# A depthwise-separable block on eight cores: output bias as a spare column of tile 0's products, and a new order of the first products

## The chip, the cores and the metric

The kernel runs on the eight cores of one Trainium2 chip (trn2), one image of the batch on each, with no traffic between cores. The time is the device time of the slowest core in microseconds; smaller is better.

## The reference

Per image x of 256 channels x 80 x 80, in fp32:

```python
h = (x - bn_mean) * (bn_gamma * rsqrt(bn_var + 1e-5)) + bn_beta
h = irfft2(rfft2(h, norm="ortho") * (alpha_real + 1j * alpha_imag), norm="ortho")   # per channel
res2 = h
y = gelu(dwconv3(conv1x1(h, pi_w, pi_b), dw_w, dw_b))
y = conv1x1(y, fpw_w, fpw_b)                    # 256 -> 256
y = gelu(conv1x1(y, ffn1_w, ffn1_b))            # 256 -> 512
y = conv1x1(y, ffn2_w, ffn2_b)                  # 512 -> 256
h = conv1x1(y, po_w, po_b) + res2
out = conv1x1(h, post_w, post_b) + x
```

The constant that the output carries is post @ (po @ ffn2_b + po_b) + post_b. This bias is what the change is about.

## The kernel before

The filter with a complex alpha is real gain times x plus an imaginary gain times a fixed Toeplitz transform along each row (z). The image is cut into 14 tiles of rows: 4, twelve times 6, 4 (320, 480 ... 480, 320 pixels). Channels lie on the partitions in two halves (KC = 2). Weights are folded at the start: w1 = ffn1 @ fpw (`make_w1`), p = post @ po (`make_p`), w2 = p @ ffn2 (`make_w2`), with their biases b1 (`make_b1`, two halves of the sum) and b_out (`make_b_out`). To keep fp32 accuracy each large product runs as three passes of fp32r parts: high x high, high x low, low x high (`products`, L325). The high part is a rounding copy on ScalarE, the low part a subtraction on VectorE.

For each tile t:

- SyncE loads x (`load_x`) and xw, the transposed input of the transform (`load_xw`).
- TensorE: `z_stage` (L338, products of 80 or 120 columns). ScalarE: `affine` (L529, gain and shift of x). VectorE: `res2` (L744, adds the scaled z). ScalarE `res_high` (L541) and VectorE `res_low` (L754) split the result into res_h and res_l, one slot of six per tile.
- TensorE `t1_stage` (pi). ScalarE `take_t1` (L552): copies to t1_sb and starts the accumulator with the middle tap. VectorE `taps` (L777): the eight other taps for both halves. ScalarE `gelu1` with the high part g1_h, VectorE `split_g1` with the low part g_l (L796).
- TensorE `w1_stage` (four output chunks), ScalarE `gelu2` (L581, two halves, each with its high part), VectorE `split_g2` (L799).
- TensorE `post_stage` (L393, post times the residual, started in out_ps) and `w2_stage` added in the same banks. ScalarE `take_out` (L597) adds b_out on the way to xres_sb, GpSimd adds x by a DMA that accumulates, SyncE stores. The last two tiles are added on VectorE instead (`add_out`, L807).

The order on every engine is written out by hand at the end of each engine's program (TensorE L471 to L516, ScalarE L630 to L680, VectorE L825 to L896), and engines meet by counting semaphores. Each engine runs its list in order, so an instruction that waits holds up all behind it. Tiles 0 to 6 are interleaved with the folding of the weights by hand; from tile 7 on a loop runs with w1 and post four tiles behind.

At the start TensorE runs five products with zeros (`WARM_UP`, L472), the halves of w1 and b1 in turn, and z of tiles 0 and 1. b_out is made by 8 one-column products (L409 to L417) into out_ps[0] after w1_stage(0), read by VectorE (`take_b_out`, L822) and waited for by `post_stage(0)` and `take_out(0)`. pi's high copy is VectorE's (`split_pi`, L723). The weights raw_w2 (post, po, ffn2), p and pi lie in the rows of t1_sb that tile 7 and later use (L139 to L142); GpSimd clears the borders of these rows when the weights have been used (L905 to L910).

Of the kernel before, what the change touches and what calls it, by code (L numbers as in the profile page):

```python
# [21 lines left out]
C, H, W = 256, 80, 80  # L22
# [14 lines left out]
WARM_UP = 5  # L37
# [14 lines left out]
ADD_BY_DMA = TILES - 2  # L52
EPS = 1e-5
# [35 lines left out]
def conv_block_program(nc, x, xw, vec, toep, raw_pi, raw_w1, raw_w2, out):  # L89
# [15 lines left out]
    with ctx:  # L105
# [36 lines left out]
        r_p, r_pi = views(late_rows[1][:, 0:2 * KC * C], [(KC, C), (KC, C)])  # L142
# [22 lines left out]
        b_out_ps = out_ps[0][:, 0:2 * KC]  # L165
# [21 lines left out]
        b_out_made, b_out_taken = sem("b_out_made"), sem("b_out_taken")  # L187
# [134 lines left out]
        def _(pe):  # L322
# [70 lines left out]
            def post_stage(t):  # L393
                if not exists(t):
                    return
                if t == 0:
                    pe.wait_ge(post_split, 2)
                    pe.wait_ge(w2_split, 2)
                    pe.wait_ge(b_out_taken, 1)
                for c in range(KC):  # L400
                    if t - 1 < ADD_BY_DMA:
                        wait_for(pe, out_taken, t - 1, KC, 1 + c)
                    else:
                        pe.wait_ge(out_added, KC * (t - 1 - ADD_BY_DMA) + 1 + c)
                    mov = [[m[:, t % RES_SLOTS, k, 0:npx(t)] for m in (res_h, res_l)] for k in range(KC)]
                    products(out_ps[c][:, 0:npx(t)], [chunk(post_hl, k, c) for k in range(KC)], mov, True, False)


            def make_b_out():  # L409
                pe.wait_ge(p_copied, 1)  # L410
                pe.wait_ge(w2_split, 1)
                for o in range(KC):
                    for i, (w, b) in enumerate(((r_p, "ffn2_b"), (r_post, "po_b"))):
                        for q in range(KC):
                            last = mm(b_out_ps[:, 2 * o:2 * o + 1], w[:, q, o * 128:(o + 1) * 128], v(b, q),  # L415
                                      start=(i == 0 and q == 0), stop=(i == 1 and q == KC - 1))
                last.then_inc(b_out_made, 1)  # L417
# [74 lines left out]
            make_b_out()  # L492
# [27 lines left out]
        def _(act):  # L520
# [113 lines left out]
            copy_w1(1)  # L634
            affine(0)
# [15 lines left out]
            gelu2(0, 1)  # L651
            res_high(3)
# [31 lines left out]
        def _(dve):  # L684
# [137 lines left out]
            def take_b_out():  # L822
                add_bias(b_out, b_out_ps, vv("post_b"), b_out_made, 1, b_out_taken)
# [76 lines left out]
        def _(pool):  # L900
# [72 lines left out]
```

## Time and profile before

| | us |
|---|---|
| median of 3 runs | 262.44 |
| lowest and highest | 261.45 and 290.68 |
| the profiled execution | 262.17 |
| its span (slowest core, 7) | 260.4 |
| spans of the eight cores | 258.1 to 260.4 |

The span runs from the first to the last instruction of a core; the time of an execution holds something more around it. Engines are named PE (TensorE, with PEld for its weight loads), DVE (VectorE), ACT (ScalarE), POOL (GpSimd) and SP (SyncE). In a row in order of time stand the start, the length to the end of the last one, the engine, the line, the operation, output and inputs, their shape and how many; the ends of pipelined instructions overlap the next start a little. Square brackets give how long the engine had idled before and what ended it. "PEclk" is the granted TensorE clock as a share of 2.4 GHz.

### The profile page before, as it was taken

How to read it: one execution, taken by the hardware profiler on the slowest of the kernel's cores; microseconds unless marked ns; L12 is line 12 of the kernel's file. 1: busy time of each engine (PE TensorE's matmuls, PEld its weight loads, DVE VectorE, ACT ScalarE, POOL GpSimd, SP SyncE). 2: the span in 40 equal slices, each digit the busy share in tenths (PEclk: the TensorE clock that was granted, in tenths of full speed). 3: DMA queues.
4: the chain of work that ended last, by engine and by line, in shares of the span. 5: the costliest groups of instructions: out<-in, count | busy, mean ns of one | idle time of the engine just before them, and what ended most of it. 6: DMA issues, size and time to landing. Idle time of an engine off the chain costs nothing.

```text
span 260.4 us, 3629 instructions; the slowest of 8 cores (258.1 to 260.4 us)
## 1 busy us (share of the span) xinstructions
PE 255.3 (98%) x1306; PEld 224.6 (86%) x1306; DVE 221.9 (85%) x341; ACT 176.3 (68%) x260; POOL 16.1 (6%) x21
## 2 busy tenths in 40 slices
PE   7989999999999999999999999999999999999995
PEld 5789999998888988888889888888898888888895
DVE  2467999999999999979799799797996999978332
ACT  4357998879649677597595785976857575656450
POOL 1000000002100100101001001010010010101000
PEclk9959999999999999999999999999999999999999
DMA  6999453221657363480762614106024042244421
GB/s 142 286 337 303 161 155 116 45 83 14 158 121 190 50 147 115 76 202 32 151 160 43 158 51 79 76 0 150 3 37 114 0 78 77 48 117 111 127 105 50
DMA packets 14520, 29.07 MB, mean 112 GB/s; under 512 B 1167, under 2 KB 12295, under 8 KB 14375
## 3 DMA queue, kind: packets, MB, share of 16 engines
q1 hardware_dynamic: 10960, 22.97, 29.5%
q0 software_dynamic: 3264, 5.74, 13.6%
q8 instruction: 10, 0.16, 0.3%
q10 hardware_dynamic: 279, 0.14, 0.2%
q14 instruction: 7, 0.06, 0.1%
HBM read 22.29 MB, written 6.55 MB: 111 GB/s over the span
## 4 chain that ended last, share of the span: by engine, by line
PE 98%; DVE 0%; issue 0%; POOL 0%; POOLq 0%
PE out_ps L330 40%; PE f_ps L330 28%; PE t_ps L330 13%; PE z_ps L350 10%; PE t_ps L473 2%; PE out_ps L438 2%; PE out_ps L465 1%; PE f_ps L455 1%; PE out_ps L415 1%; PE t_ps L446 1%; DVE x_sb L752 0%; DVE xres_sb L814 0%; POOL t_sb L901 0%; POOLq L966 0%
## 5 line engine op out<-in xcount | busy, mean ns | idle before, releaser
L789 DVE SCALAR_TENSOR_TENSOR acc_sb<-t_sb,vecs,acc_sb 128x480 f32<-128x480 f32 (+1 forms) x224 | 139.8, 691 | 1.4 <-ACT acc_sb L565 1.4
L591 ACT ACTIVATE g_sb<-f_ps,b 128x480 f32<-128x480 f32 (+1 forms) x56 | 35.7, 639 | 37.3 <-PE f_ps L330 37.2
L803 DVE TENSOR_TENSOR g_l<-g_sb,g_h 128x960 fp32r<-128x960 f32 (+1 forms) x28 | 31.1, 1110 | 18.2 <-ACT g_h L595 18.2
L330 PE MATMUL f_ps<-g_h,w_h 128*128 128x480 f32 (+1 forms) x112 | 42.3, 378 | 0.2 <-issue 0.2
L330 PE MATMUL f_ps<-g_h,w_l 128*128 128x480 f32 (+1 forms) x112 | 41.4, 370 | 0.0
L330 PE MATMUL out_ps<-g_l,w_h 128*128 128x480 f32 (+1 forms) x112 | 41.4, 369 | 0.0
L330 PE MATMUL out_ps<-g_h,w_l 128*128 128x480 f32 (+1 forms) x112 | 41.3, 369 | 0.0
L330 PE MATMUL f_ps<-g_l,w_h 128*128 128x480 f32 (+1 forms) x112 | 41.3, 369 | 0.0
L330 PE MATMUL out_ps<-g_h,w_h 128*128 128x480 f32 (+1 forms) x112 | 41.2, 368 | 0.0
L350 PEld LDWEIGHTS z_ps<-toep_sb,xw_sb 120*128 120x128 f32 (+1 forms) x224 | 28.8, 201 | 1.6 <-DMA xw_sb<-in_xw 0.9
L350 PE MATMUL z_ps<-toep_sb,xw_sb 120*128 120x120 f32 (+1 forms) x224 | 29.4, 286 | 0.7 <-DVE x_sb L752 0.7
L605 ACT ACTIVATE xres_sb<-out_ps,b_out 128x480 f32<-128x480 f32 (+1 forms) x24 | 15.5, 651 | 18.7 <-PE out_ps L330 18.7
L595 ACT ACTIVATE g_h<-g_sb 128x960 fp32r<-128x960 f32 (+1 forms) x28 | 27.1, 969 | 0.9
L913 POOL DMA_DIRECT2D xres_sb<-in_x x12 | 14.6, 1214 | 184.9 <-ACT xres_sb L605 184.9
L330 PEld LDWEIGHTS f_ps<-g_h,w_h 128*128 128x128 f32 x112 | 21.1, 188 | 3.3 <-issue 0.5
L330 PEld LDWEIGHTS out_ps<-g_h,w_h 128*128 128x128 f32 x112 | 21.0, 188 | 3.2 <-issue 0.4
L330 PEld LDWEIGHTS out_ps<-g_h,w_l 128*128 128x128 f32 x112 | 21.0, 188 | 2.8
L330 PEld LDWEIGHTS f_ps<-g_l,w_h 128*128 128x128 f32 x112 | 21.0, 188 | 2.7
L330 PEld LDWEIGHTS out_ps<-g_l,w_h 128*128 128x128 f32 x112 | 21.0, 188 | 2.7
L330 PEld LDWEIGHTS f_ps<-g_h,w_l 128*128 128x128 f32 x112 | 21.0, 188 | 2.5
L563 ACT ACTIVATE t_sb<-t_ps,vecs 128x480 f32<-128x480 f32 (+1 forms) x26 | 17.0, 653 | 7.4 <-PE t_ps L330 7.4
L330 PE MATMUL out_ps<-res_h,post_l 128*128 128x480 f32 (+1 forms) x56 | 20.7, 370 | 0.0
(78 smaller groups left out, 354.2 us busy)
## 6 DMA issues: line engine op xcount, KB each, us to landing
xw_sb<-in_xw SPq DMA_DIRECT2D x12, 512.0 KB, 6.4
x_sb<-in_x SPq DMA_DIRECT2D x12, 480.0 KB, 7.3
out<-xres_sb SPq DMA_DIRECT2D x12, 480.0 KB, 3.1
xres_sb<-in_x POOLq DMA_DIRECT2D x11, 480.0 KB, 6.0
t_sb<-in_raw_w SPq DMA_DIRECT2D x1, 1024.0 KB, 12.5
xw_sb<-in_xw SPq DMA_DIRECT2D x2, 320.0 KB, 6.3
x_sb<-in_x SPq DMA_DIRECT2D x2, 320.0 KB, 7.1
g_sb<-in_raw_w SPq DMA_DIRECT2D x2, 256.0 KB, 3.9
```

The source lines that it names most:

```text
L330: ins = mm(dst, stat[i][a], mov[i][b], start=(first and i == 0 and p == 0), stop=(last and i == n - 1 and p == len(PASSES) - 1))
L350: last = mm(z[:, 1 - e, g * rows * HW:(g + 1) * rows * HW], xw_sb[0:rows * HW, t % XW_SLOTS, 2 * g + e, c * 128:(c + 1) * 128], toep_sb[0: ...
L415: last = mm(b_out_ps[:, 2 * o:2 * o + 1], w[:, q, o * 128:(o + 1) * 128], v(b, q), start=(i == 0 and q == 0), stop=(i == 1 and q == KC - 1))
L438: last = mm(out_ps[k], r_fpw[:, q, k * 128:(k + 1) * 128], r_ffn1[:, q, :], start=(q == 0), stop=(q == KC - 1))
L473: mm(t1_ps[0][:, 0:256], zeros[:, 0:128], zeros[:, 0:256], start=True, stop=True)
L563: activation(t1_rows([t], k), image_rows(src), ACT.Identity, bias=v("pi_b", k)).then_inc(t1_taken, 1)
L591: activation(g2_sb[:, c, 0:npx(t)], f1_ps[c % 2][:, 0:npx(t)], ACT.Gelu, bias=b1[:, c:c + 1]).then_inc(gelu2_done, 1)
L595: activation(g2_h[:, two, 0:npx(t)], g2_sb[:, two, 0:npx(t)], ACT.Copy).then_inc(g2_h_done, 1)
L605: activation(xres_sb[:, t % 2, k, 0:npx(t)], out_ps[k][:, 0:npx(t)], ACT.Identity, bias=b_out[:, k:k + 1]).then_inc(out_taken, 1)
L789: stt(a, t1_rows(tiles, k, dh, dw), tap_w(dh, dw, k), a, ALU.mult, ALU.add) \
L803: tt(g2_l[:, two, 0:npx(t)], g2_sb[:, two, 0:npx(t)], g2_h[:, two, 0:npx(t)].bitcast(f32), ALU.subtract).then_inc(g2_l_done, 1)
L913: pool.dma_start(xres_sb[:, t % 2, :, 0:npx(t)], rows_of(x, t), accum_op=ALU.add) \
```

## The change

1. b_out is no longer made by products of its own. GpSimd writes ffn2_b, which lies as two columns over 128 partitions, to DRAM as one row (256 pieces of 4 bytes), and then spreads that row over all partitions. VectorE multiplies po by it (`multiply_po`, two operations of 256 columns, after `split_post`), ScalarE sums along the rows (`bias_dot`, with accum_out) and writes the sum plus po_b as high part in two spare columns behind tile 0's pixels of res_h; VectorE writes the low part (`bias_low`) to res_l. `post_stage(0)` runs over 322 columns instead of 320. Before taking tile 0's output, `take_out(0)` adds post_b to the spare column and keeps it as b_out.
2. On TensorE z of tile 0 stands ahead of the second half of b1, with one product of zeros between them, and four instead of five stand at the start. VectorE takes b1 (`take_b1`) after res_low(0) instead of before res2(0).
3. The high copy of pi moves from VectorE to ScalarE (`copy_pi`, ahead of `affine(0)`).

The core of the diff:

```diff
-WARM_UP = 5
+WARM_UP, FILL = 4, 1
...
+BIAS_COLUMNS = 2
...
-        b_out_ps = out_ps[0][:, 0:2 * KC]
+        b_out_ps = [ps[:, npx(0):npx(0) + 1] for ps in out_ps]
...
-                    pe.wait_ge(b_out_taken, 1)
+                    pe.wait_ge(bias_h_done, KC)
+                    pe.wait_ge(bias_l_done, KC)
+                columns = npx(t) + (BIAS_COLUMNS if t == 0 else 0)
...
-            def make_b_out():
-                pe.wait_ge(p_copied, 1)
-                pe.wait_ge(w2_split, 1)
-                for o in range(KC):
-                    for i, (w, b) in enumerate(((r_p, "ffn2_b"), (r_post, "po_b"))):
-                        for q in range(KC):
-                            last = mm(b_out_ps[:, 2 * o:2 * o + 1], w[:, q, o * 128:(o + 1) * 128], v(b, q),
-                                      start=(i == 0 and q == 0), stop=(i == 1 and q == KC - 1))
-                last.then_inc(b_out_made, 1)
...
+            keep_warm(WARM_UP)
             make_w1(0)
             make_b1(0)
             make_w1(1)
+            z_stage(0)
+            keep_warm(FILL)
             make_b1(1)
-            z_stage(0)
             z_stage(1)
...
-            make_b_out()
...
-                if t == 0:
-                    act.wait_ge(b_out_taken, 1)
...
+                    if t == 0:
+                        activation(b_out[:, k:k + 1], b_out_ps[k], ACT.Identity, bias=v("post_b", k)) \
+                            .then_inc(b_out_taken, 1)
+                        act.wait_ge(b_out_taken, k + 1)
...
+            def copy_pi():
+                act.wait_ge(pi_loaded, 16)
+                activation(pi_hl[0][:, :, :], r_pi, ACT.Copy).then_inc(pi_split, 1)
...
+            def bias_dot():
+                act.wait_ge(po_multiplied, 1)
+                for q in range(KC):
+                    activation(po_ffn2[:, q, :], po_ffn2[:, q, :], ACT.Identity, accum_out=po_dot[:, q:q + 1]) \
+                        .then_inc(po_dotted, 1)
+                for q in range(KC):
+                    act.wait_ge(po_dotted, q + 1)
+                    activation(res_h[:, 0, q, npx(0):npx(0) + BIAS_COLUMNS],
+                               po_dot[:, q:q + 1].to_broadcast([128, BIAS_COLUMNS]), ACT.Identity,
+                               bias=v("po_b", q)).then_inc(bias_h_done, 1)
...
+            copy_pi()
             affine(0)
...
             gelu2(0, 1)
+            bias_dot()
             res_high(3)
...
+            def multiply_po():
+                dve.wait_ge(raw2_loaded, 16)
+                dve.wait_ge(row_spread, 16)
+                for q in range(KC):
+                    last = tt(po_ffn2[:, q, :], r_po[:, q, :], ffn2_b_all, ALU.mult)
+                last.then_inc(po_multiplied, 1)
...
             split_post()
+            multiply_po()
             taps(1, 2, 3)
             res2(3)
-            take_b_out()
             taps(1, 3, 4)
             res_low(3)
+            bias_low()
...
+            pool.dma_start(ffn2_b_row.rearrange("o (k p) -> o k p", k=KC),
+                           vec[:, at:at + KC].rearrange("p (o k) -> o k p", o=1),
+                           allow_slow_non_contiguous=True).then_inc(row_loaded, 16)
+            pool.wait_ge(row_loaded, 16)
+            pool.wait_ge(raw2_loaded, 16)
+            pool.dma_start(ffn2_b_all, ffn2_b_row[0].partition_broadcast(128)).then_inc(row_spread, 16)
```

TensorE's order at the start of its program, before the change (L473 the zeros, L438 w1, L446 b1, L350 z of tiles 0 and 1; the number of columns is the last one):

```order
L473 MATMUL t_ps<-t_sb 128x256 x5
L438 MATMUL out_ps<-g_sb 128x512 x2
L446 MATMUL t_ps<-vecs,g_sb 128x1 x4
L438 MATMUL out_ps<-g_sb 128x512 x2
L446 MATMUL t_ps<-vecs,g_sb 128x1 x4
L350 MATMUL z_ps<-toep_sb,xw_sb 128x80 x8
L350 MATMUL z_ps<-toep_sb,xw_sb 128x120 x8
```

and with it (L471 the zeros, L436 w1, L444 b1, L357 z):

```order
L471 MATMUL t_ps<-t_sb 128x256 x4
L436 MATMUL out_ps<-g_sb 128x512 x2
L444 MATMUL t_ps<-vecs,g_sb 128x1 x4
L436 MATMUL out_ps<-g_sb 128x512 x2
L357 MATMUL z_ps<-toep_sb,xw_sb 128x80 x8
L471 MATMUL t_ps<-t_sb 128x256
L444 MATMUL t_ps<-vecs,g_sb 128x1 x4
L357 MATMUL z_ps<-toep_sb,xw_sb 128x120 x8
```

The four products of b1's second half have moved behind z of tile 0, with a product of zeros ahead of them.

VectorE's order from post's split (L768) to the second tap after res_low(3) (L761), before the change:

```order
L768 TENSOR_TENSOR post_l<-t_sb,post_h 128x512
L789 SCALAR_TENSOR_TENSOR acc_sb<-t_sb,vecs,acc_sb 128x480 x2
L752 SCALAR_TENSOR_TENSOR x_sb<-z_ps,bn,x_sb 128x480 x2
L740 TENSOR_TENSOR b_out<-out_ps,vecs 128x2
L789 SCALAR_TENSOR_TENSOR acc_sb<-t_sb,vecs,acc_sb 128x480 x2
L761 TENSOR_TENSOR res_l<-x_sb,res_h 128x960
L789 SCALAR_TENSOR_TENSOR acc_sb<-t_sb,vecs,acc_sb 128x480 x2
```

and with it (L788 post's split, L847 po times the bias row, L855 the low part of the bias):

```order
L788 TENSOR_TENSOR post_l<-t_sb,post_h 128x512
L847 TENSOR_TENSOR t_sb<-t_sb 128x256 x2
L809 SCALAR_TENSOR_TENSOR acc_sb<-t_sb,vecs,acc_sb 128x480 x2
L772 SCALAR_TENSOR_TENSOR x_sb<-z_ps,bn,x_sb 128x480 x2
L809 SCALAR_TENSOR_TENSOR acc_sb<-t_sb,vecs,acc_sb 128x480 x2
L781 TENSOR_TENSOR res_l<-x_sb,res_h 128x960
L855 SCALAR_TENSOR_TENSOR res_l<-po_dot,vecs,res_h 128x2 x2
L809 SCALAR_TENSOR_TENSOR acc_sb<-t_sb,vecs,acc_sb 128x480 x2
```

Two operations of 256 columns stand ahead of res2(3) (L752, now L772), take_b_out (L740) is gone, and two small ones stand behind res_low(3).

On ScalarE the four operations of bias_dot stand between gelu2(0, 1) and res_high(3).

## Rows read from the trace of the kernel before

**Rows 1.** The page: busy us (share of the span) xinstructions.

```profile
PE 255.3 (98%) x1306; PEld 224.6 (86%) x1306; DVE 221.9 (85%) x341; ACT 176.3 (68%) x260; POOL 16.1 (6%) x21
```

**Rows 2.** Spans of three cores and their mean granted clock.

```profile
core 2: 259.5 us, clock 0.993
core 3: 258.1 us, clock 1.000
...
core 7: 260.4 us, clock 0.985
```

**Rows 3.** Cores 3, 7: stretch, busy us (x) by engine, PEclk, DMA share.

```profile
14.20:20.40 6.20, 6.20 (x45) 5.95 (x45) 4.85 (x10) 5.51 (x11) 0.00 (x0) 1.00 0.98 317
...
14.20:20.40 6.20, 6.19 (x26) 6.20 (x27) 3.92 (x7) 4.22 (x8) 0.00 (x0) 0.50 0.99 318
```

**Rows 4.** TensorE: start us, us, what [idle before <-until]; core 7, then 3.

```profile
10.23 0.59 PE L438 MATMUL out_ps<-g_sb 128*128 128x512 f32 x1
10.66 0.95 PE L446 MATMUL t_ps<-vecs,g_sb 128*128 128x1 f32 x8
11.47 1.99 PE L350 MATMUL z_ps<-toep_sb,xw_sb 80*128 80x80 f32 x16
...
14.21 3.74 PE L350 MATMUL z_ps<-toep_sb,xw_sb 120*128 120x120 f32 x16 [0.74 <-DVE x_sb L752]
...
13.95 2.02 PE L350 MATMUL z_ps<-toep_sb,xw_sb 120*128 120x120 f32 x16 [0.74 <-DVE x_sb L752]
```

**Rows 5.** ScalarE on x (L537), then VectorE on taps (L789): cores 3, 2, 7.

```profile
15.07 1.47 ACT L537 ACTIVATE x_sb<-x_sb,bn 128x480 f32<-128x480 f32 x2 [0.31 <-DMA x_sb<-in_x]
...
16.46 1.46 ACT L537 ACTIVATE x_sb<-x_sb,bn 128x480 f32<-128x480 f32 x2 [1.24 <-DMA x_sb<-in_x]
...
15.00 1.47 ACT L537 ACTIVATE x_sb<-x_sb,bn 128x480 f32<-128x480 f32 x2
...
19.82 7.03 DVE L789 SCALAR_TENSOR_TENSOR acc_sb<-t_sb,vecs,acc_sb 128x320 f32<-128x320 f32 x15 [0.38 <-ACT acc_sb L565]
...
21.27 7.03 DVE L789 SCALAR_TENSOR_TENSOR acc_sb<-t_sb,vecs,acc_sb 128x320 f32<-128x320 f32 x15 [0.38 <-ACT acc_sb L565]
...
22.07 7.03 DVE L789 SCALAR_TENSOR_TENSOR acc_sb<-t_sb,vecs,acc_sb 128x320 f32<-128x320 f32 x15 [0.79 <-ACT acc_sb L565]
```

**Rows 6.** Two stretches of core 7; PE, PEld, DVE, ACT, POOL busy.

```profile
31.40:49.00 17.60, 17.60 (x118) 16.77 (x118) 17.60 (x28) 15.62 (x26) 0.46 (x2) 1.00 0.42 117
49.00:69.60 20.60, 20.56 (x113) 17.95 (x111) 20.60 (x30) 16.13 (x24) 1.33 (x1) 1.00 0.25 60
```

**Rows 7.** Core 7 in time near 69.7 us: VectorE, then TensorE.

```profile
68.45 1.16 DVE L796 TENSOR_TENSOR g_l<-acc_sb,g_h 128x960 fp32r<-128x960 f32 x1
...
69.71 0.46 PE L330 MATMUL f_ps<-g_h,w_h 128*128 128x480 f32 x1 [0.15 <-issue]
```

**Rows 8.** Core 7, TensorE in time: b_out's products (L415).

```profile
35.94 1.84 PE L415 MATMUL out_ps<-vecs,t_sb 128*128 128x1 f32 x16
```

**Rows 9.** Core 7, VectorE in time, 35.9 to 42 us.

```profile
35.97 0.69 DVE L768 TENSOR_TENSOR post_l<-t_sb,post_h 128x512 fp32r<-128x512 f32 x1
36.58 1.34 DVE L789 SCALAR_TENSOR_TENSOR acc_sb<-t_sb,vecs,acc_sb 128x480 f32<-128x480 f32 x2
...
39.08 0.15 DVE L740 TENSOR_TENSOR b_out<-out_ps,vecs 128x2 f32<-128x2 f32 x1
...
40.41 1.16 DVE L761 TENSOR_TENSOR res_l<-x_sb,res_h 128x960 fp32r<-128x960 f32 x1
```

**Rows 10.** Core 7, ScalarE in time, 38 to 41 us.

```profile
38.28 0.74 ACT L595 ACTIVATE g_h<-g_sb 128x640 fp32r<-128x640 f32 x1
39.20 1.01 ACT L548 ACTIVATE res_h<-x_sb 128x960 fp32r<-128x960 f32 x1 [0.18 <-DVE x_sb L752]
```

**Rows 11.** The page's DMA queues: packets, MB, share of 16 engines.

```profile
q0 software_dynamic: 3264, 5.74, 13.6%
...
q10 hardware_dynamic: 279, 0.14, 0.2%
```

More of the change, by code:

```diff
@@ L141, in conv_block_program @@
         r_post, r_po, r_ffn2 = views(raw2, [(KC, C), (KC, C), (KC, E2)])
-        r_p, r_pi = views(late_rows[1][:, 0:2 * KC * C], [(KC, C), (KC, C)])
+        r_p, r_pi, po_ffn2 = views(late_rows[1][:, 0:3 * KC * C], [(KC, C), (KC, C), (KC, C)])
+        ffn2_b_all = late_rows[1][:, 3 * KC * C:3 * KC * C + C]
+        ffn2_b_row = nc.dram_tensor("ffn2_b_row", (1, C), f32, kind="Internal").ap()
+        po_dot = sb("po_dot", [128, KC])
         acc_sb = sb("acc_sb", [128, 2, KC, PAIR_PX])
@@ L186, in conv_block_program @@
         b1_made, b1_taken = sem("b1_made"), sem("b1_taken")
-        b_out_made, b_out_taken = sem("b_out_made"), sem("b_out_taken")
+        b_out_taken = sem("b_out_taken")
+        row_loaded, row_spread = sem("row_loaded"), sem("row_spread")
+        po_multiplied, po_dotted = sem("po_multiplied"), sem("po_dotted")
+        bias_h_done, bias_l_done = sem("bias_h_done"), sem("bias_l_done")
         w1_copied, p_copied, w2_copied = sem("w1_copied"), sem("p_copied"), sem("w2_copied")
@@ L404, in post_stage @@
                         pe.wait_ge(out_added, KC * (t - 1 - ADD_BY_DMA) + 1 + c)
-                    mov = [[m[:, t % RES_SLOTS, k, 0:npx(t)] for m in (res_h, res_l)] for k in range(KC)]
-                    products(out_ps[c][:, 0:npx(t)], [chunk(post_hl, k, c) for k in range(KC)], mov, True, False)
-            def make_b_out():
-                pe.wait_ge(p_copied, 1)
-                pe.wait_ge(w2_split, 1)
-                for o in range(KC):
-                    for i, (w, b) in enumerate(((r_p, "ffn2_b"), (r_post, "po_b"))):
-                        for q in range(KC):
-                            last = mm(b_out_ps[:, 2 * o:2 * o + 1], w[:, q, o * 128:(o + 1) * 128], v(b, q),
-                                      start=(i == 0 and q == 0), stop=(i == 1 and q == KC - 1))
-                last.then_inc(b_out_made, 1)
+                    mov = [[m[:, t % RES_SLOTS, k, 0:columns] for m in (res_h, res_l)] for k in range(KC)]
+                    products(out_ps[c][:, 0:columns], [chunk(post_hl, k, c) for k in range(KC)], mov, True, False)
             def w2_stage(t):
@@ L468, in make_w2, with keep_warm @@
                 last.then_inc(w2_made, 1)
+            def keep_warm(n):
+                for _ in range(n):
+                    mm(t1_ps[0][:, 0:256], zeros[:, 0:128], zeros[:, 0:256], start=True, stop=True)
             pe.wait_ge(zeros_set, 1)
-            for _ in range(WARM_UP):
-                mm(t1_ps[0][:, 0:256], zeros[:, 0:128], zeros[:, 0:256], start=True, stop=True)
+            keep_warm(WARM_UP)
             make_w1(0)
@@ L724, in split_pi @@
                 dve.wait_ge(pi_loaded, 16)
-                copy(pi_hl[0][:, :, :], r_pi[:, :, :]).then_inc(pi_split, 1)
                 dve.wait_ge(pi_split, 1)
@@ L810, in add_out @@
                 dve.wait_ge(xres_loaded[t % 2], 16)
+                dve.wait_ge(b_out_taken, KC)
                 for k in range(KC):
@@ L820, in take_b1, with bias_low @@
                 add_bias(b1, b1_part(1), b1[:, :], b1_made, KC, b1_taken)
-            def take_b_out():
-                add_bias(b_out, b_out_ps, vv("post_b"), b_out_made, 1, b_out_taken)
+            def multiply_po():
[4 more added lines that the diff above has]
+                last.then_inc(po_multiplied, 1)
+            def bias_low():
+                for q in range(KC):
+                    dve.wait_ge(po_dotted, q + 1)
+                    dve.wait_ge(bias_h_done, q + 1)
+                    h = res_h[:, 0, q, npx(0):npx(0) + BIAS_COLUMNS].bitcast(f32)
+                    stt(res_l[:, 0, q, npx(0):npx(0) + BIAS_COLUMNS],
+                        po_dot[:, q:q + 1].to_broadcast([128, BIAS_COLUMNS]), v("po_b", q), h,
+                        ALU.add, ALU.subtract).then_inc(bias_l_done, 1)
             dve.wait_ge(vecs_loaded, 16)
@@ L829, in _ @@
             split_pi()
-            take_b1()
             res2(0)
             res_low(0)
+            take_b1()
             res2(1)
@@ L904, in _ @@
             nc.gpsimd.memset(t1_sb[:, :, 0:1, :], 0.0).then_inc(pads_zeroed, 1)
+            at = VEC["ffn2_b"]
+            pool.dma_start(ffn2_b_row.rearrange("o (k p) -> o k p", k=KC),
[4 more added lines that the diff above has]
+            pool.dma_start(ffn2_b_all, ffn2_b_row[0].partition_broadcast(128)).then_inc(row_spread, 16)
             pool.wait_ge(w2_made, 2)
-            pool.wait_ge(b_out_made, 1)
+            pool.wait_ge(po_dotted, KC)
             pool.wait_ge(pi_split, 2)
```

## The prediction

> **What bounds the kernel now.** I read the page's totals first, then the cores, then the waits and the order in time of the first 75 us. TensorE is busy for 98% of the span [rows 1]. That invites a simple sum: work taken from TensorE is time won. The spans of the cores [rows 2] already say that something else matters: core 3 needs 258.1 us, core 2 259.5, core 7 260.4, with the same work.
>
> Three things are to be seen. First, the clock. From 14.2 to 20.4 us core 7 was granted 0.50 (1.2 GHz), core 3 1.00 (2.4 GHz) [rows 3]. Ahead of the fall core 7 had run one-column products (b1) and 80-column products (z of tile 0) and then idled 0.74 us for res2(0), before z of tile 1; core 3 idled as long and kept the clock [rows 4].
>
> Second, the landing of x of tile 1. ScalarE's affine(1) waits for it in core 3 (starts 15.07) and core 2 (16.46), in core 7 it does not (15.00) [rows 5]. From affine(1) hang res2(1), res_high(1), take_t1(0) and VectorE's taps of tile 0. Their long row starts at 19.82 in core 3, 4.75 us after affine(1), and at 21.27 in core 2, 4.81 after, so core 2, with its mean clock of 0.993, lost almost nothing by the clock. In core 7 it starts at 22.07, where 15.00 + 4.75 would be 19.75: this 2.3 us is the difference between the spans of cores 7 and 3 [rows 2, 5].
>
> Third, and the heart of this case: from there on VectorE is full. In 31.4 to 49.0 and 49.0 to 69.6 us it is busy 17.60 of 17.60 and 20.60 of 20.60 us, beside 17.60 and 20.56 of TensorE [rows 6]. The two run at one pace and meet at the low half of tile 2's first gelu (g_l, L796): it ends at 68.45 + 1.16 = 69.61, and w1_stage(2) starts at 69.71 after 0.15 us idle [rows 7]. TensorE comes there only some 0.15 us ahead of VectorE. What TensorE saves before 69.7 us is waited away there; what VectorE gets more before it moves the end in full.
>
> **The change part by part.** (1) b_out's products go: 16 records, 1.84 us of TensorE [rows 8], of which 0.1 overlaps the next, so 1.7. Tile 0's post products get 2 columns more, 12 of them, under 0.02 together. That is worth 1.7 if TensorE sets the pace and 0 by rows 6 and 7. I take 0. What is late next: z of tile 4 could start 1.7 us earlier, but it wants res2(3), which VectorE comes to later than before, by (2).
>
> (2) VectorE gets two products of 128x256 (multiply_po) ahead of two taps and res2(3). split_post, 512 wide, takes 0.69 and res_low, 960 wide, 1.16 [rows 9]: 1.05 ns a column, 0.42 for 256; the next starts 0.08 before an end (36.58 after 35.97 + 0.69), so 0.34 each, 0.7 for both. take_b_out goes (0.15, less that overlap: 0.07) [rows 9], and two two-column operations come (bias_low), of its kind and length: 0.15 to 0.4 by how much they wait, I take 0.25. The wait for the spread row I take at nothing: it is asked for as soon as raw_w2 has landed, which split_post, make_p and make_w2 also read, and is needed only at 36.6; were it late, VectorE would stand and every microsecond would count in full.
>
> (3) ScalarE gets bias_dot between gelu2(0,1) and res_high(3). Its 640-wide copy takes 0.74, the 960-wide one 1.01 [rows 10]: 256 columns by that slope 0.42, two 0.8. What writing out a sum along the row adds is in no row: 0 to another small operation of 0.15 each; I take 0.1 each. Two two-column copies at 0.15 and a wait of like length make 0.4. Together 1.4, bounds 1.1 and 2.2. ScalarE is free near 39.0 and waits 0.18 there for res2(3) [rows 10]. Now res_high(3) starts near 40.3 and ends near 41.3, where VectorE is ready for res_low(3) at 40.41 + 0.7 - 0.07 = 41.04 [rows 9]. VectorE waits 0.2 (bounds 0 and 0.9). Queued behind it are the rest of tile 1's taps and g_l of tiles 0 to 2, and TensorE's t1_stage(3) waits for the same res_low(3).
> The sum for VectorE: 0.7 - 0.07 + 0.25 + 0.2 = 1.1 us, bounds 0.8 and 1.9; all of it later at 69.7 and at the end.
>
> (4) take_out(0) gets two one-column operations with a wait each, 0.3 to 0.8 us of ScalarE, ahead of take_t1(4) and gelu1(2). ScalarE is busy 16.13 of 20.60 us there [rows 6]. I take 0; with the cover gone, 0.8.
>
> (5) The front. z of tile 0 moves ahead of half of b1, one of five warm-up products goes from the start to between them, and the copy of pi (a 512-wide one, by the slope above 0.64 us on ScalarE) goes from VectorE to ScalarE ahead of affine(0). At worst it delays affine(0) by that, which core 2 covers, since it waits for x of tile 1 until 16.46. In core 7's times [rows 4] b1's half takes 11.47 - 10.66 = 0.81, and the filling product, two records of 256 columns, as much as one of 512: 10.66 - 10.23 = 0.43. z of tile 0, 1.99, starts at 10.66 and ends at 12.65; z of tile 1 then starts at 12.65 + 0.43 + 0.81 = 13.9 at the latest, instead of 14.21, and without an idle. I take it that the clock then holds. Core 7's chain is bound by x instead: 19.75 for 22.07, 2.3 us less (the other bound is 0: the clock falls nonetheless). Core 2 gains nothing.
>
> (6) POOL issues the turning of the bias row: 256 pieces of 4 bytes where the DMA engines are busy nearly all the time (0.98 in [rows 3]). Queue 10's small packets took 0.2% of 16 x 260.4 us for 279, 30 ns each; queue 0's 2 KB ones 13.6% for 3264, 174 ns [rows 11]. Sixteen on each engine are 0.5 to 2.8 us by which x of tile 1 may land later. I take 0.5, since these are small, and 0 as the bound below, if they fall into gaps.
>
> By the Trainium skill (DMA: Bandwidth & Descriptors, Specifications) a transfer under 512 bytes is carried out as a read-modify-write. No row here shows one of 4 bytes; by that rule part 6 leans towards its upper end.
>
> **The sum.** The slowest core is then core 2: 259.5 + 1.1 (2, 3) + 0.5 (6) = 261.1 us; core 7 has 260.4 - 2.3 + 1.1 + 0.5 = 259.7. The profiled execution took 262.17, which is 1.77 around its span of 260.4, so **262.9 us**. It lies 0.3 under the median of the runs (262.44). The forecast is thus no change that a measurement of this kernel tells: it tells about 2%, 5.2 us.
>
> **The rivals.** A, the clock falls all the same on some core. For it: the one-column products now stand right before z of tile 1. Against it: no idle. Core 7 then has 260.4 + 1.1 = 261.5, or 0.5 more with (6): 263.3 to 263.8 us.
> B, TensorE's saving counts. For it: 98% busy, and a meeting within 0.15 us. Against it: a VectorE without a gap. With VectorE's additions hidden, core 2 gives 259.5 - 1.7 = 257.8, so 259.6 us.
> C, the 4-byte pieces cost their upper end: 262.9 + 2.3 = 265.2 us. For it: nothing like them is in the trace. Against it: queue 10.
> D, the slow side: four warm-up products, an idle until the weights land, and the full clock comes late. Place: the 8 records of w1, 0.43 each at full clock and twice that at half, 3.4 us, and z of tile 0, at most what tile 1's lost, 3.74 - 2.02 = 1.7 us [rows 4]; the wait for x covers about 0.7. 262.9 + 4.4 = 267.3 us. It passes 2% at 267.7, that is with a fall of the clock behind it. Against it: in all rows of before warm-up and w1 follow closely, and a gap of a few tenths is short beside 0.74, which core 3 survived.
>
> **How the numbers follow.** Forecast 0.50, A 0.20, B 0.13, C 0.12, D 0.05. The range takes in the forecast with its bounds, A and C, up to 265.2, and part of the way to B, from 260.6; B's and D's own times are left out, 0.18. No case reaches 257.2 by itself: faster 0.02. Slower takes D and more: 0.03.
>
> **What would show it.** Right: clock 1.00 on every core from 13 to 21 us; no idle ahead of z of tile 1; waits of TensorE between 36 and 70 us of about 1.7 + 1.1 = 2.8 us; bias_dot near 1.4 us; the way from the taps' long row to the end of tile 2's g_l longer by 1.1 us (in core 7 now 69.61 - 22.07 = 47.54). Wrong: that way as before or shorter with TensorE busy through; affine(1) later by 1 us or more; a stretch at 0.50.

## The result, and the profile after

The changed kernel takes 288.72 us (median of 6 runs, 287.82 to 296.32), the kernel before, run beside it, 262.24 us. The ratio is 1.102 [1.100, 1.105]: slower by 10%, where the prediction said 262.9 us, 0.2% over the kernel before's 262.44, with 265.2 as its upper end. It missed by 26 us. One execution of the six on either side (296.32 and 290.68 us) fell into a slower state of the chip, which the kernel before shows too: medians here are over all runs, ratios leave such runs out.

The page of the changed kernel, its row of busy times, stands against [rows 1]:

```profile
PE 257.5 (89%) x1290; PEld 224.9 (78%) x1290; DVE 222.7 (77%) x343; ACT 178.3 (62%) x269; POOL 17.7 (6%) x23
```

The profiled execution took 291.2 us, and its span is 289.4 us for 260.4, but no engine has much more to do: TensorE is busy 2.2 us longer with 16 records fewer, VectorE 0.8, ScalarE 2.0. So the time is in waits. The 40 slices of the page, each 7.2 us, say where:

```profile
PE   8400099997999999999999999999999999999996
...
PEclk9955557999999999999999999999999999999999
DMA  7959579932321665463616545050412306052531
GB/s 153 30 20 96 21 243 304 238 104 88 111 72 14 147 136 142 72 207 53 168 57 137 142 68 159 7 133 0 78 60 34 102 0 136 4 121 83 136 116 45
```

TensorE stands still in the third, fourth and fifth slice, and the clock goes down with it. What released it is in the waits, here those of core 0, the slowest (engine and line, what it waited for, us in total, times, longest):

```profile
POOL t_sb L946 <- DMA t_sb<-in_raw_w: 44.6, 1, 44.6
...
PE z_ps L357 <- DMA xw_sb<-in_xw: 25.2, 1, 25.2
ACT pi_h L617 <- DMA t_sb<-in_raw_pi: 25.0, 1, 25.0
```

Three loads from DRAM, issued on SP's queue in the first 7 us, land late. The issues of the same core from 0 to 45 us (KB each, us from issue to landing) put them beside the new transfer:

```profile
t_sb<-in_raw_w SPq DMA_DIRECT2D x1, 1024.0 KB, 39.9
...
xw_sb<-in_xw SPq DMA_DIRECT2D x1, 320.0 KB, 33.2
x_sb<-in_x SPq DMA_DIRECT2D x1, 320.0 KB, 35.9
...
t_sb<-in_raw_pi SPq DMA_DIRECT2D x1, 256.0 KB, 33.2
...
ffn_b_row<-in_vec POOLq DMA_DIRECT2D x1, 1.0 KB, 34.4
```

The turning of the bias row (`ffn_b_row<-in_vec`, 256 pieces of 4 bytes, 1 KB in all) needs 34.4 us from its issue at 1.6. What SP's queue issued from 2.6 us on lands with it or after it: xw and pi at about the same time (36), x of tile 0 3 us later, raw_w2 some 11 us later. The four loads of raw_w1, issued by 2.1 us, landed after 3.7 and 4.9 us (medians of two each). The cores differ, and their spans follow the row: it needed 34.4 and 31.5 us in cores 0 and 1 (spans 289.4 and 288.7), 21.9 to 28.6 in the other six (280.0 to 284.1). And yet the DMA engines show little of it. Core 0 by stretches (us, then busy us of PE, PEld, DVE, ACT and POOL, the granted clock, the time that the DMA packets took as a share of 16 engines, which can pass 1 as packets overlap, GB/s):

```profile
8.00:12.00 4.00, 2.40 (x8) 1.01 (x7) 1.25 (x2) 1.19 (x2) 0.00 (x0) 1.00 0.95 22
12.00:26.00 14.00, 0.00 (x0) 0.00 (x0) 0.14 (x1) 0.00 (x0) 0.00 (x0) 0.55 0.62 47
26.00:36.00 10.00, 0.09 (x1) 0.12 (x1) 0.00 (x0) 0.00 (x0) 0.00 (x0) 0.50 1.17 37
```

Between 8 and 36 us the DMA engines are counted as busy for 0.62 to 1.17 and move 22 to 47 GB/s, where the kernel before moves some 317 at a share of 0.98 [rows 3]. A DMA engine counted as busy need thus not be moving much: read the share together with the GB/s.

The rest of the loss can be followed through four instructions of core 0: z of tile 0, affine(1), the taps' long row, and then tile 2's g_l (start, us, engine and line, in brackets the idle time before and what ended it; from four cuts of the order in time):

```profile
35.91 1.97 PE L357 MATMUL z_ps<-toep_sb,xw_sb 80*128 80x80 f32 x8 [25.20 <-DMA xw_sb<-in_xw]
```
```profile
42.29 0.79 ACT L538 ACTIVATE x_sb<-x_sb,bn 128x480 f32<-128x480 f32 x1 [0.46 <-DMA x_sb<-in_x]
```
```profile
49.43 1.01 DVE L809 SCALAR_TENSOR_TENSOR acc_sb<-t_sb,vecs,acc_sb 128x320 f32<-128x320 f32 x2 [0.47 <-ACT acc_sb L566]
```
```profile
96.81 1.16 DVE L816 TENSOR_TENSOR g_l<-acc_sb,g_h 128x960 fp32r<-128x960 f32 x1
```

The cut gives 8 of the 16 records of tile 0's z in 1.97 us, where before all 16 took 1.99 [rows 4]: 1.2 GHz, after the long idle. The long row of taps starts at 49.43 instead of 22.07 in core 7 before [rows 5]: 27.4 us. From there to the end of tile 2's g_l it is 48.54 us for 47.54 before: 1.0. From that end to the end of the span it is 289.4 - 97.97 = 191.4, and was 260.4 - 69.61 = 190.8: 0.6. The three add up to the 29.0 us between the two spans. The second is the term that the prediction worked out; the first is its part 6, which it took at 0.5, with the low clock that follows the wait; the third it does not have.

### The profile page after: what moved, and what is told of

It is laid out like the page before. It is cut to its first block, busy times and chain, and to the rows that moved or that the text cites. A ratio compares the mean times of both kernels' runs of the same rounds, so it can differ in the third digit from the quotient of the medians.

```text
span 289.4 us, 3614 instructions; the slowest of 8 cores (280.0 to 289.4 us)
## 1 busy us (share of the span) xinstructions
PE 257.5 (89%) x1290; PEld 224.9 (78%) x1290; DVE 222.7 (77%) x343; ACT 178.3 (62%) x269; POOL 17.7 (6%) x23
## 4 chain that ended last, share of the span: by engine, by line
PE 80%; DMA 11%; ACT 3%; DVE 2%; issue 1%; SPq 1%; DVEq 0%
PE out_ps L337 35%; PE f_ps L337 25%; DMA xw_sb<-in_xw 11%; PE t_ps L337 10%; PE z_ps L357 9%; DVE acc_sb L809 2%; PE out_ps L463 1%; ACT x_sb L538 1%; PE f_ps L453 1%; PE t_ps L444 1%; ACT g_h L596 1%; ACT g_sb L592 0%; PE t_ps L471 0%; ACT res_h L549 0%; SPq L286 0%
## 5 line engine op out<-in xcount | busy, mean ns | idle before, releaser
L357 PE MATMUL z_ps<-toep_sb,xw_sb 120*128 120x120 f32 (+1 forms) x224 | 31.1, 297 | 26.3 <-DMA xw_sb<-in_xw 25.2
L357 PEld LDWEIGHTS z_ps<-toep_sb,xw_sb 120*128 120x128 f32 (+1 forms) x224 | 30.4, 212 | 28.3 <-issue 27.7
L772 DVE SCALAR_TENSOR_TENSOR x_sb<-z_ps,bn,x_sb 128x480 f32<-128x480 f32 (+1 forms) x28 | 18.4, 694 | 4.9 <-ACT x_sb L538 2.5
L538 ACT ACTIVATE x_sb<-x_sb,bn 128x480 f32<-128x480 f32 (+1 forms) x28 | 19.8, 760 | 3.1 <-DMA x_sb<-in_x 3.1
```

Source lines behind the costliest of these rows:

```text
L357: last = mm(z[:, 1 - e, g * rows * HW:(g + 1) * rows * HW], xw_sb[0:rows * HW, t % XW_SLOTS, 2 * g + e, c * 128:(c + 1) * 128], toep_sb[0: ...
L538: activation(a, a, ACT.Identity, bias=bn_col(shift_x, k), scale=bn_col(gain_x, k)).then_inc(affine_done, 1)
L772: stt(y, z, bn_col(gain_z, k), y, ALU.mult, ALU.add).then_inc(res2_done, 1)
```

## The experiments

Each kernel ran on one chip beside the kernel before; its ratio to that one is given, so that kernels run on different chips can be compared. The five kernels named pieces_ are single runs without an interval; the runs of the kernel before beside them spread over 1.2 us or less, and most of the differences read from them are of many microseconds.

### Who costs 26 us

Two kernels take the row's DMA apart from all the rest. **before_row** is the kernel before with nothing but that DMA, whose row nobody reads:

```diff
+        ffn2_b_row = nc.dram_tensor("ffn2_b_row", (1, C), f32, kind="Internal").ap()
...
+            pool.dma_start(ffn2_b_row.rearrange("o (k p) -> o k p", k=KC),
+                           vec[:, at:at + KC].rearrange("p (o k) -> o k p", o=1),
+                           allow_slow_non_contiguous=True).then_inc(row_loaded, 16)
+            pool.wait_ge(row_loaded, 16)
```

> The kernel before, with nothing added but the DMA that writes ffn2_b as one row to DRAM in 256 pieces of 4 bytes, issued by GpSimd at the start; nobody reads the row. Theory P (the pieces hold up SyncE's transfers of xw, pi, x and raw_w2 behind them): about 286 to 291 us, with x of tile 0 landing some 20 to 28 us later than in the kernel before. Rival Q (GpSimd's later broadcast, the waits on it or the new order of the first products hold up the start): 262 to 263 us.

**row_input** is the changed kernel without it: the row comes in as an input, and all other parts of the change stay.

```diff
-            pool.dma_start(ffn2_b_row.rearrange("o (k p) -> o k p", k=KC),
-                           vec[:, at:at + KC].rearrange("p (o k) -> o k p", o=1),
-                           allow_slow_non_contiguous=True).then_inc(row_loaded, 16)
-            pool.wait_ge(row_loaded, 16)
...
+        "ffn2_b_row": a["ffn2_b"].reshape(1, -1),
```

> The changed kernel with the row ffn2_b given as an input of its own, so that the 256 pieces of 4 bytes are gone and only the broadcast over the partitions is left. Theory P: the 26 us are gone. What is left of the change then shows: by the prediction without its part 6, 262.4 us (VectorE sets the pace up to tile 2, 1.1 us more, the clock held). If TensorE's saving counts: 259.6 us. If the rest of the change (Q) holds up the start: over 280 us.

Measured: before_row 287.98 us, ratio 1.090 [1.085, 1.096]; row_input 263.19 us, 1.0047 [1.0029, 1.0066]. By the ratio, which rests on two runs of before_row, the DMA alone brings 23.7 us (22.3 to 25.0), by the medians 25.8; the whole rest of the change brings 1.2. The change as a whole brings 26.8 (26.2 to 27.4), so the two nearly close it; up to 2 us are left, and the row's landing, which differs from core to core by more than that, can hold them. In before_row's core 0 it lands after 25.9 us, in the eight cores after 23.7 to 30.0:

```profile
ffn_b_row<-in_vec POOLq DMA_DIRECT2D x1, 1.0 KB, 25.9
```

So part 6 it is. What about it is slow? It is issued by GpSimd, it reads scattered words, it has 256 pieces, it writes 4 bytes at a time, and these lie side by side. Five kernels, all of them the kernel before with a transfer that nobody reads, change one of these each. Their edits are shown against before_row; where only lines with a plus stand, they replace its dma_start, and a call may be cut after the lines that differ.

**pieces_hw** issues the same transfer from ScalarE, whose queue the page lists as hardware_dynamic where GpSimd's is software_dynamic, and **pieces_sbuf** reads as many 4-byte pieces from DRAM but writes them to SBUF:

```diff
-            pool.dma_start(ffn2_b_row.rearrange("o (k p) -> o k p", k=KC),
+            act.dma_start(ffn2_b_row.rearrange("o (k p) -> o k p", k=KC),
```
```diff
+            for k in range(KC):
+                pool.dma_start(row_sb[:, k:k + 1], vec[:, at + k:at + k + 1],
+                               allow_slow_non_contiguous=True).then_inc(row_loaded, 16)
```

> before_row with the 256 pieces of 4 bytes issued on ScalarE's queue behind toep instead of GpSimd's. If the pieces themselves are slow, whoever issues them: 280 to 290 us and over 20 us to landing. If it is GpSimd's queue (descriptors written by software): 262 to 265 us, landing in under 8 us.

> The kernel before with two DMAs of GpSimd's queue that read the same 256 elements of 4 bytes from DRAM, but write them to 128 partitions of SBUF, 4 bytes in each, instead of to DRAM. If writing small pieces to DRAM is what is slow (theory W): 262 to 265 us. If reading them is: over 280 us.

Measured: pieces_hw 297.14 us (before: 262.25), pieces_sbuf 262.15. GpSimd's queue is not the cause, nor are reads of 4 bytes, nor their number. In pieces_sbuf the two halves land soon, after 5.3 to 6.3 us in the eight cores:

```profile
row_sb<-in_vec POOLq DMA_DIRECT2D x2, 0.5 KB, 5.3
```

It is the writing to DRAM. The number of packets is not it either: pieces_hw has 258 more on ScalarE's queue than the kernel before (537 for 279), before_row only 48 more on GpSimd's (3312 for 3264). Three kernels then vary the writes: **pieces_half** writes 128 of the pieces, **pieces_8b** 128 pieces of 8 bytes side by side (as many bytes, half as many writes), and **pieces_apart** 256 pieces of 4 bytes, each 512 bytes behind the last:

```diff
-            pool.dma_start(ffn2_b_row.rearrange("o (k p) -> o k p", k=KC),
-                           vec[:, at:at + KC].rearrange("p (o k) -> o k p", o=1),
+            pool.dma_start(ffn2_b_row[:, 0:128].rearrange("o (k p) -> o k p", k=1),
+                           vec[:, at:at + 1].rearrange("p (o k) -> o k p", o=1),
```
```diff
+            pool.dma_start(ffn2_b_row.rearrange("o (p k) -> (o p) k", k=KC), vec[:, at:at + KC],
```
```diff
-        ffn2_b_row = nc.dram_tensor("ffn2_b_row", (1, C), f32, kind="Internal").ap()
+        ffn2_b_row = nc.dram_tensor("ffn2_b_row", (1, C, 128), f32, kind="Internal").ap()
...
+            pool.dma_start(ffn2_b_row[:, :, 0].rearrange("o (k p) -> o k p", k=KC),
```

> before_row with half of the pieces: 128 of 4 bytes, one column of the bias, written to neighbouring addresses of DRAM. If each piece has its price in turn: landing after about half the 24 to 26 us, 273 to 276 us in all. If it is one long delay whatever the count: 285 us and more.

> before_row with 128 pieces of 8 bytes in the order in which they lie in SBUF's layout (both columns together), written to neighbouring addresses: the same bytes in half the pieces. If the price is by the piece: as pieces_half, 273 to 276 us. If by the bytes: 286 to 290 us.

> before_row with the same 256 pieces of 4 bytes written to DRAM 512 bytes apart instead of side by side. If each small write costs by itself: 286 to 290 us as before_row. If it is that many writes meet in the same short stretch of DRAM (theory M: each has to wait for the one before it): 262 to 266 us.

Measured, beside 261.95 us for the kernel before: pieces_half 276.81, pieces_8b 269.59, pieces_apart 262.35. The landings in core 0, in this order (over the eight cores 10.2 to 17.8, 7.0 to 11.2 and 8.3 to 10.3):

```profile
ffn_b_row<-in_vec POOLq DMA_DIRECT2D x1, 0.5 KB, 17.0
```
```profile
ffn_b_row<-in_vec POOLq DMA_DIRECT2D x1, 1.0 KB, 7.0
```
```profile
ffn_b_row<-in_vec POOLq DMA_DIRECT2D x1, 1.0 KB, 10.3
```

What decides is that the pieces lie side by side: the same 256 writes, each 512 bytes behind the last and in as many packets as in before_row (3312), give a time 0.4 us over the kernel before's median, which is within the spread of its runs. No other distance than 512 bytes was run. Half the neighbouring writes cost 14.9 us, well over half of before_row's 23.7. pieces_8b did less harm than either theory had said, 7.6 us, half as much as pieces_half with the same number of writes and twice the bytes. That is open: a count of writes alone does not explain it. Two things differ: a partition's two words make one piece, so that the order of the addresses is another, and a stretch of DRAM of a given length takes half as many writes. No run separates them.

How the pieces hold up the others is to be seen in pieces_half, core 0, 0 to 45 us in 40 slices of 1.1 us (DMA: the engines' busy tenths; GB/s: what they moved):

```profile
DMA  0299499789979541139999999899999998869400
GB/s 0 44 253 206 148 189 21 15 22 18 18 11 22 15 18 4 15 76 313 329 365 300 316 385 371 280 289 297 340 358 350 275 241 237 334 189 244 178 22 0
```

From the seventh slice to the seventeenth, 6.8 to 19 us, all queues of the core together move 4 to 22 GB/s, with the engines counted as busy for most of it; two slices later the rate is back at 280 to 385. The loads of SP's queue stand in that stretch with the rest. The same row of GB/s for pieces_8b and pieces_apart:

```profile
GB/s 0 29 279 333 102 78 27 21 15 35 182 301 301 302 323 349 385 331 349 273 311 322 338 320 312 266 394 335 178 262 40 15 0 61 324 88 324 113 0 0
```
```profile
GB/s 0 58 299 229 186 144 182 190 277 349 306 348 329 339 365 286 279 290 341 340 281 281 263 304 257 381 160 47 4 12 254 189 98 306 66 0 0 44 313 371
```

In pieces_8b the low stretch is 4 slices long, in pieces_half 11, and in pieces_apart there is none, although its row lands after 10.3 us and pieces_8b's after 7.0. So it is not the transfer's own time that tells its harm, but how long the rest stands. The apart pieces are not quite free for the first loads: xw of tile 0 lands after 6.8 to 9.1 us for 6.1 to 7.2 before.

### The parts of the change by themselves

**front_only** is the kernel before with part 5 alone: z of tile 0 between the halves of b1, the filling product, the copy of pi on ScalarE. **bias_only** is row_input without these.

```diff
-WARM_UP = 5
+WARM_UP, FILL = 4, 1
...
+            z_stage(0)
+            keep_warm(FILL)
             make_b1(1)
-            z_stage(0)
             z_stage(1)
...
+            copy_pi()
             affine(0)
```

> The kernel before with the new front alone: z of tile 0 ahead of half of b1, one product of zeros between them, four at the start, pi's high copy on ScalarE, b1 taken after res_low(0). b_out as before. If the clock holds on all cores and x of tile 1 bounds the slowest: 261.3 us (0.9 under before). If the clock still falls on some core: 262.0 to 262.4. If four products at the start delay the full clock: 264 us and more.

> The kernel before with the new way of the output bias alone, the row given as an input: no b_out products on TensorE, multiply_po, bias_dot, bias_low, spare columns, take_out(0) with its two extra steps. If VectorE sets the pace until tile 2: 262.2 + 1.1 = 263.3 us. If TensorE does: 262.2 - 1.7 = 260.5 us.

Measured: front_only 261.35 us, ratio 0.9981 [0.9967, 0.9995]; bias_only 263.83, 1.0069 [1.0051, 1.0087]. Front and bias part thus add up to row_input's 1.0047 within its interval. In front_only the eight spans are 258.1 to 259.7 us and every clock 0.999 or 1.000. Core 7, in time, against [rows 4]:

```profile
10.11 1.91 PE L350 MATMUL z_ps<-toep_sb,xw_sb 80*128 80x80 f32 x16
11.86 0.64 PE L473 MATMUL t_ps<-t_sb 128*128 128x256 f32 x2
12.33 0.95 PE L446 MATMUL t_ps<-vecs,g_sb 128*128 128x1 f32 x8
13.48 2.04 PE L350 MATMUL z_ps<-toep_sb,xw_sb 120*128 120x120 f32 x16 [0.20 <-DMA xw_sb<-in_xw]
```

z of tile 1 starts 0.73 us earlier, takes 2.04 us instead of 3.74, and waits 0.20 us for its data instead of 0.74 for res2(0).

The bias part is read in row_input, core 2, which had the full clock. VectorE in time, against [rows 9]:

```profile
35.78 0.76 DVE L846 TENSOR_TENSOR t_sb<-t_sb 128x256 f32<-128x256 f32 x2
36.45 1.34 DVE L808 SCALAR_TENSOR_TENSOR acc_sb<-t_sb,vecs,acc_sb 128x480 f32<-128x480 f32 x2
...
38.96 1.34 DVE L808 SCALAR_TENSOR_TENSOR acc_sb<-t_sb,vecs,acc_sb 128x480 f32<-128x480 f32 x2
40.33 1.16 DVE L780 TENSOR_TENSOR res_l<-x_sb,res_h 128x960 fp32r<-128x960 f32 x1
41.40 0.35 DVE L854 SCALAR_TENSOR_TENSOR res_l<-po_dot,vecs,res_h 128x2 fp32r<-128x2 f32 x2
41.66 1.34 DVE L808 SCALAR_TENSOR_TENSOR acc_sb<-t_sb,vecs,acc_sb 128x480 f32<-128x480 f32 x2
```

From start to start multiply_po takes 36.45 - 35.78 = 0.67 us and bias_low 41.66 - 41.40 = 0.26. ScalarE beside it:

```profile
38.14 0.40 ACT L626 ACTIVATE t_sb<-t_sb 128x256 f32<-128x256 f32 x1
38.44 0.18 ACT L626 ACTIVATION_READ_ACCUMULATOR t_sb<-t_sb 128x1 f32 x1
...
38.94 0.47 ACT L630 ACTIVATE res_h<-po_dot,vecs 128x2 fp32r<-128x2 f32 x2
39.31 0.99 ACT L548 ACTIVATE res_h<-x_sb 128x960 fp32r<-128x960 f32 x1
```

bias_dot takes 39.31 - 38.14 = 1.17 us. VectorE's res_low(3), which needs the res_high(3) behind it, starts at 40.33, where the taps before it would have let it start at 40.22 (38.96 + 1.34, less the overlap of 0.08): about 0.1 us of waiting. At the other end, from the long row's 21.28 to the end of tile 2's g_l, 68.64 + 1.16 = 69.80, it is 48.52 us, 0.98 more than in [rows 5, 7]. Over the eight cores of row_input it is 48.52 to 48.56, over those of the kernel before 47.53 to 47.55:

```profile
68.64 1.16 DVE L815 TENSOR_TENSOR g_l<-acc_sb,g_h 128x960 fp32r<-128x960 f32 x1
```

TensorE's waits of the same core from 31.4 to 71 us are 2.1 us, where the prediction had 2.8:

```profile
PE z_ps L356 <- DVE x_sb L771: 1.1, 2, 0.6
PE t_ps L336 <- DVE res_l L780: 1.0, 1, 1.0
```

**no_b_out** is front_only without b_out's products, and with nothing in their place: the biases of po and of ffn2 are left out of the output.

```diff
-            make_b_out()
...
-                add_bias(b_out, b_out_ps, vv("post_b"), b_out_made, 1, b_out_taken)
+                copy(b_out[:, :], vv("post_b")).then_inc(b_out_taken, 1)
```

> front_only without b_out's 8 products and their wait; b_out is post_b alone (po's and ffn2's biases are left out of the output), nothing is added. If VectorE sets the pace up to tile 2: as front_only, 261.35 us, within 0.3, with TensorE waiting about 1.7 us more between 35 and 70 us. If TensorE's 1.7 us count: 259.6 us.

Measured: 261.54 us, ratio 0.9979 [0.9964, 0.9994], as front_only's 0.9981. What TensorE saves turns into waits for VectorE. Of its 1.7 us, 1.3 stand in TensorE's waits of core 3, 31.4 to 71 us, where the kernel before has none for VectorE:

```profile
PE t_ps L329 <- DVE res_l L756: 1.0, 1, 1.0
PE z_ps L349 <- DVE x_sb L747: 0.3, 1, 0.3
```

VectorE goes its way unmoved: from the long row at 20.88 to the end of g_l, 67.27 + 1.16, it is 47.55 us, the 47.54 of before (47.54 to 47.56 in all eight cores).

### The 0.7 us that no part explains

With spans up to 261.2 in row_input, the way up to 69.8 us longer by 1.0, and the front not longer, there are some 0.7 us more behind g_l: 191.4 for 190.7 in core 2. The only thing that differs there is where the buffers lie: po_dot, 8 bytes a partition, is allotted ahead of acc_sb, g1 and g2, and moves them by 8 bytes. **row_input_last** allots it after them.

```diff
-        po_dot = sb("po_dot", [128, KC])
         acc_sb = sb("acc_sb", [128, 2, KC, PAIR_PX])
...
+        po_dot = sb("po_dot", [128, KC])
```

> row_input with one change: the tile po_dot, 8 bytes in each partition, is allocated behind all others instead of ahead of acc_sb, g1 and g2, so that these start where they did in the kernel before. In row_input a tile's period from z to z was 17.49 us and in the kernel before 17.43, every w1 and w2 stage a little longer (24 products 5.23 for 5.20). Theory S (the shifted start of g1 and g2 costs TensorE about 1 ns a product): 0.7 us less than row_input, 262.5 us, period 17.43. Rival (spread columns, semaphores or the clock): as row_input, 263.2 us.

Measured: 262.47 us, ratio 1.0020 [1.0010, 1.0031], 0.7 us less than row_input by the ratios, as the shifted addresses had it. The two ratios come from different chips, and their intervals touch; the trace is the firmer evidence. A tile of core 2 in the chain that ended last (start, us, what) shows the same; row_input first, row_input_last behind it:

```profile
106.18 1.78 PE z_ps L356 x16
107.96 5.23 PE f_ps L336 x24
113.19 7.85 PE out_ps L336 x36
```
```profile
105.50 1.78 PE z_ps L356 x16
107.28 5.21 PE f_ps L336 x24
112.49 7.82 PE out_ps L336 x36
```

From z to z it is 17.49 us (106.18 to 123.67) in row_input and 17.43 (105.50 to 122.93) in row_input_last, as in the kernel before: 0.06 a tile, over a dozen tiles 0.7 us. On every core it is 17.48 or 17.49 us where po_dot comes first (row_input, bias_only, the changed kernel) and 17.42 or 17.43 where it does not (the kernel before, front_only, row_input_last). The 24 f_ps products (from g1) take 5.23 for 5.21, the 36 of out_ps (24 of them from g2) 7.85 for 7.82; the 16 records of z, whose operands are allotted ahead of po_dot, take the same.

### A version with VectorE relieved

**po_on_gpsimd** is row_input_last with multiply_po on GpSimd, which waits there anyway.

```diff
-            multiply_po()
...
+            pool.wait_ge(row_spread, 16)
+            for q in range(KC):
+                last = nc.gpsimd.tensor_tensor(po_ffn2[:, q, :], r_po[:, q, :], ffn2_b_all, ALU.mult)
+            last.then_inc(po_multiplied, 1)
```

> row_input_last with the two products po x bias row on GpSimd (before its last two memsets) instead of VectorE. VectorE then keeps of the additions only bias_low and its wait for ScalarE, about 0.3 us. If VectorE's additions are the price of the new bias: 0.7 us under row_input_last (262.47), 261.8. If not, or if GpSimd's work slows VectorE by as much: 262.4 and more.

Measured: 262.92 us, ratio 1.0040 [1.0023, 1.0057]. The expected gain isn't there. In core 2 VectorE comes to the taps ahead of res_low(3) 0.5 us earlier, counted from the long row, than in row_input_last, and then waits 0.73 us for ScalarE's res_high(3), which bias_dot holds back (first VectorE, then ScalarE):

```profile
40.10 1.16 DVE L780 TENSOR_TENSOR res_l<-x_sb,res_h 128x960 fp32r<-128x960 f32 x1 [0.73 <-ACT res_h L548]
```
```profile
37.91 0.40 ACT L626 ACTIVATE t_sb<-t_sb 128x256 f32<-128x256 f32 x1
...
39.08 0.99 ACT L548 ACTIVATE res_h<-x_sb 128x960 fp32r<-128x960 f32 x1
```

multiply_po and bias_dot lie side by side ahead of res_low(3): the later of the two counts, not their sum. To win, both would have to go. The way from the long row to tile 2's g_l is 48.51 to 48.55 us on five cores, as in row_input_last (48.50 to 48.57), 48.66 and 48.68 on two, and 49.84 on core 4, whose span is the longest. On core 2, one of the two, VectorE's g_l of 640 columns takes 0.99 us instead of 0.82 near GpSimd's two products. Whether that makes this version slower by 0.2% than row_input_last isn't settled; the two ran on different chips, and their intervals overlap.

## Why the prediction was wrong

**Part 6, the row's turning: the failed step, a term too small by fifty times.** The prediction priced 256 pieces at 0.5 us, and at 2.8 at most, by the time that packets of two other queues took [rows 11]. Neither queue writes small neighbouring pieces to DRAM, so neither bounded it. By before_row it is 23.7 us (22.3 to 25.0), by the cut through core 0 27.4 with the low clock behind it. Rival C had named the cause and the sign, with a price of 2.3 us more, a tenth of the true one. Of the signs named as "wrong", two came: affine(1) starts at 34.8 to 42.5 us in the eight cores instead of 15 to 16.5, and there is a stretch at 0.50 (26 to 36 us in core 0), here behind an idle of TensorE for its data.

The Trainium skill (DMA: Bandwidth & Descriptors, Specifications) has transfers under 512 bytes carried out as read-modify-write. The prediction let it lean towards the upper end and no further. No trace here shows the read-modify-write itself. What the runs show is that the size of a piece alone does not set the price: 256 writes of 4 bytes each 512 bytes behind the last cost 0.4 us in a single run, the same ones side by side 23.7. That neighbouring pieces rewrite the same stretch and so wait for each other would fit both, but is argued, not seen by itself.

**Part 1, b_out's products worth nothing: held.** no_b_out against front_only is 0.9979 to 0.9981, where 1.7 us would be 0.0065, and VectorE's way is 47.55 for 47.54. Rival B falls with it.

**Parts 2 and 3, VectorE +1.1 us: held.** Measured +0.98: multiply_po 0.67 (0.7 was taken), bias_low 0.26 (0.25), the wait for ScalarE 0.1 (0.2), less take_b_out. bias_dot was 1.17 us for 1.4: the sum's writing out costs 0.1 each, as taken, and the two narrow operations 0.37 for 0.4, but each 256-wide copy holds ScalarE for 0.30 from start to start, where the prediction took its full length of 0.42.

**Part 4, take_out(0) worth nothing: held as far as it shows.** In row_input the two added operations take 0.24 and 0.25 us, 0.57 of ScalarE from start to start; the sum closes without them.

**Part 5, the front: held in sum, not on every core.** front_only came to 261.35 us; by the prediction's own numbers, core 2 as the last at 259.5, it is 261.3. Against the kernel before on the same chip that is 0.5 us less (0.1 to 0.9), where the prediction had 0.9. Core 7's span fell from 260.4 to 258.2, 2.2 us for the 2.3 foretold, and core 2 won nothing (259.7 for 259.5). Rival D, a late full clock, would show as a lower mean; all eight were at 0.999 or more. But over all runs that its ratio rests on, front_only had a mean clock under 0.995 on 6 of 96 cores; the kernel before beside it had one on 63 of 168. In core 0 of row_input the clock was at 0.74 over 13 to 19.5 us, in part at 0.50 (1.2 GHz), and the idle ahead of z of tile 1 that the prediction had taken to be gone was there:

```profile
14.02 3.40 PE L356 MATMUL z_ps<-toep_sb,xw_sb 120*128 120x120 f32 x16 [0.76 <-DMA xw_sb<-in_xw]
```

So rival A is rarer, not gone.

**The sum without part 6** is 262.4 us. row_input gave 263.19 and row_input_last 262.47. What was missing is the 0.7 us of the shifted tiles, and nothing in the diff's operations would have told it. That row_input_last comes so near is partly luck: against the kernel before on its own chip it is 0.5 us slower, where the sum without part 6 has no change, because the front brought less than foretold. And the prediction misread its own forecast: 262.9 lies 0.5 us above the median of 262.44, not 0.3 under it.

## What to carry to other kernels

A kind of transfer that the trace doesn't show can't be bounded by the packets of another kind: ask of each new DMA where it writes, how small a piece, and what lies beside it, and keep small neighbouring writes to DRAM out of the time in which the first loads land. Here an input that holds the row does away with the cost (row_input); of all versions run that leave nothing out of the result, front_only (261.35 us, ratio 0.9981) alone is faster than both kernels, and by less than a usual measurement of this kernel tells. And where one engine has no gap, count each edit on it in full, but lay additions of two engines ahead of the same instruction side by side and take the later.

## What the runs showed of the hardware

- Neighbouring 4-byte writes to DRAM, with eight cores at it: 128 of them land after 10.2 to 17.8 us (pieces_half), 256 after 23.7 to 30.0 (before_row) and 21.9 to 34.4 (the changed kernel); 128 of 8 bytes after 7.0 to 11.2. Each 512 bytes behind the last, 256 land after 8.3 to 10.3 us and leave the kernel's time as it was within the spread of the runs; 4-byte pieces read into SBUF take 5.3 to 6.3.
- For a part of that time the core's queues together move some 5 to 35 GB/s for some 300, though the DMA engines are mostly counted as busy: 12 us in pieces_half's core 0, 4.5 us in pieces_8b's.
- Moving g1 and g2 by 8 bytes makes the 48 products a tile that read them longer by about 1 ns each (5.23 for 5.21 us over 24). Why wasn't looked into.
- ScalarE writes a sum along the row in an instruction of its own, 0.18 us, started 0.1 ahead of the end of the one before it, which costs 0.1 us a sum.
